# Row selects as one wide comparison a unit, edge values applied while gathered rows are copied

## The edit

The select of a sorted chunk was row-equal times value, one instruction a chunk with both as per-partition scalars. It is now row-equal alone, one instruction a unit with the row broadcast along the columns. The value multiplies the gathered rows instead: the one copy of a unit becomes one multiply of 128 columns a chunk, with the value as per-partition scale.

```diff
             def copy_rows(layer, i, u):
                 t = i * UNITS + unit_at(layer, u)
-                n = len(chunks(u)) * P
                 act.wait_ge(brow_gathered, t + 1)
                 act.wait_ge(bsummed, t + (1 if u == 0 else 0))
-                nc.scalar.copy(brows[:, u % 2, 0:n], brow_ps[:, 0:n]).then_inc(brow_ready, 1)
+                for c, b in enumerate(chunks(u)):
+                    at = slice(c * D, (c + 1) * D)
+                    last = nc.scalar.mul(brows[:, u % 2, at], brow_ps[:, at], bval[:, bass.ds(i * CHUNKS + b, 1)])
+                last.then_inc(brow_ready, 1)
...
             def block_selects(layer, i, u):
                 t = i * UNITS + unit_at(layer, u)
                 dve.wait_ge(bsummed, t + (1 if u == 0 else 0))
-                for c, b in enumerate(chunks(u)):
-                    at = bass.ds(i * CHUNKS + b, 1)
-                    v.tensor_scalar(bsel[:, u % 2, c, :], iota, brow[:, at], bval[:, at], ALU.is_equal, ALU.mult
-                                    ).then_inc(bsel_ready, 1)
+                n, b = len(chunks(u)), chunks(u)[0]
+                v.tensor_tensor(bsel[:, u % 2, 0:n, :], iota.unsqueeze(1).broadcast_to([P, n, W]),
+                                brow[:, bass.ds(i * CHUNKS + b, n)].unsqueeze(2).broadcast_to([P, n, W]), ALU.is_equal
+                                ).then_inc(bsel_ready, n)
```

## The program it belongs to

```python
def spmm(h):
    return jax.ops.segment_sum(adj_val[:, None] * h[adj_col], adj_row, num_segments=N)
h = E
acc = E
for _ in range(LAYERS):          # 2 layers, 200,000 edges, adj_row sorted
    h = _l2norm(spmm(h))
    acc = acc + h
graph_item_embs = acc / (LAYERS + 1)
...
select = W_K * _l2norm(sess_emb)
scores = select @ _l2norm(graph_item_embs).T
```

## The kernel as it stood

| | before |
|---|---|
| time, median of 3 (lowest to highest) | 3074.27 us (3071.09 to 3077.01) |
| profiled execution: time, span | 3077.62 us, 3075.8 us |
| busy: TensorE, VectorE, ScalarE, GpSimd | 2643.0, 2156.4, 1645.5, 2083.2 us |
| first layer, 200 to 1400 us: busy TensorE, VectorE, ScalarE, GpSimd | 1103.93, 976.72, 631.19, 841.12 us |
| second layer, 1500 to 2650 us: the same | 1072.07, 801.56, 741.99, 859.61 us |
| selects, line 1358, 128 columns | x2700, mean 365 ns |
| copies of gathered rows, line 1032 | 512 columns 584 ns, 384 columns 478 ns |
| GpSimd waits for indices, first and second layer stretch | 145.5 us, 21.1 us |

### Its profile

How to read it: one execution, slowest core, us unless ns; L and a number is a source line. 1 busy time by engine, 2 the same in 40 slices (tenths; PEclk the granted TensorE clock), 3 DMA queues, 4 the chain that set the end, 5 groups by cost and what they waited for, 6 DMA issues and landing times.

```text
span 3075.8 us, 99261 instructions
## 1 busy us (share of the span) xinstructions
PE 2643.0 (86%) x36527; PEld 2239.5 (73%) x36528; DVE 2156.4 (70%) x7090; ACT 1645.5 (53%) x3593; POOL 2083.2 (68%) x2040
## 2 busy tenths in 40 slices
PE   4899999999999999998599999999999999716677
PEld 3778888888888888887378887888887888614344
DVE  5788888888788788885357777777776676515555
ACT  1355555555555555556057666666676666513444
POOL 6777776777677676774677777777776777277630
PEclk8899999999899999999599999999999999856778
DMA  7421111112111111111522222222222222188994
GB/s 137 67 55 47 47 47 49 47 47 51 45 47 50 46 48 48 48 48 41 143 54 78 72 65 75 68 72 73 65 74 63 72 74 64 53 89 95 157 151 187
DMA packets 201720, 219.81 MB, mean 71 GB/s; under 512 B 103896, under 2 KB 155186, under 8 KB 201234
## 3 DMA queue, kind: packets, MB, share of 16 engines
q0 software_dynamic: 68224, 146.21, 24.0%
q1 hardware_dynamic: 133010, 67.11, 7.9%
HBM read 168.30 MB, written 44.87 MB: 69 GB/s over the span
## 4 chain that ended last, share of the span: by engine, by line
PE 52%; DVE 15%; POOL 10%; issue 9%; ACT 9%; DMA 3%; DVEq 1%; SPq 0%; ACTq 0%; POOLq 0%
PE py L728 17%; PE win L707 9%; PE win L740 8%; POOL arena L625 7%; PE pt L766 6%; PE py L740 5%; DVE stages L1358 5%; ACT arena L1038 4%; POOL gnat L625 3%; DVE arena L1336 2%; PE pm L717 2%; ACT stages L1032 2%; DVE temps L1400 2%; DMA gnat<-gm_scratch,cidx 2%; ACT temps L1055 1%
## 5 line engine op out<-in xcount | busy, mean ns | idle before, releaser
L625 POOL DMA_INDIRECT arena<-in_L_rec_E,idx_ring x916 | 1007.2, 1100 | 422.2 <-issue 259.7
L1358 DVE TENSOR_SCALAR stages<-arena,stages 128x128 f32<-128x128 f32 x2700 | 769.5, 365 | 499.7 <-PE win L740 292.2
L625 POOL DMA_INDIRECT arena<-h_scratch,idx_ring x916 | 883.0, 964 | 329.7 <-issue 308.6
L728 PE MATMUL py<-gnat,arena 128*32 128x128 f32 x21600 | 767.7, 281 | 88.8 <-ACT arena L1038 76.3
L728 PEld LDWEIGHTS py<-gnat,arena 128*32 128x32 f32 x21600 | 557.5, 111 | 192.6 <-ACT arena L1038 132.8
L1025 ACT ACTIVATE arena<-pm,stages 128x512 f16<-128x512 f32 (+1 forms) x756 | 484.3, 641 | 285.0 <-PE pm L717 250.9
L740 PE MATMUL win<-stages 128*128 128x128 f32 x3600 | 545.3, 293 | 47.9 <-DVE stages L1358 46.9
L1032 ACT COPY stages<-py 128x512 f32<-128x512 f32 (+1 forms) x756 | 407.5, 539 | 295.5 <-PE py L728 228.4
L740 PEld LDWEIGHTS win<-stages 128*128 128x128 f32 x3600 | 449.2, 194 | 153.3 <-issue 129.7
L1336 DVE TENSOR_SCALAR arena<-arena 128x128 f32<-128x128 f32 x1840 | 497.2, 363 | 74.5 <-PE win L707 46.9
L1038 ACT ACTIVATE arena<-arena,stages 128x512 f32<-128x512 f16 (+1 forms) x756 | 513.3, 679 | 0.1
(11 more groups left out here) (213 smaller groups left out, 2215.1 us busy)
## 6 DMA issues: line engine op xcount, KB each, us to landing
scores<-stages SPq DMA_DIRECT2D x24, 768.0 KB, 21.5
arena<-in_L_rec_E,idx_ring POOLq DMA_INDIRECT x916
arena<-h_scratch,idx_ring POOLq DMA_INDIRECT x916
gm_scratch<-temps SPq DMA_DIRECT2D x48, 256.0 KB
h_scratch<-temps SPq DMA_DIRECT2D x24, 256.0 KB, 2.4
small<-in_L_rec_E SPq DMA_DIRECT2D x24, 256.0 KB
scores<-arena SPq DMA_DIRECT2D x8, 768.0 KB, 4.2
arena<-gm_scratch,cidx POOLq DMA_INDIRECT x100, 15.7
```

The lines of the kernel that those rows point to most:

```text
L625: nc.gpsimd.indirect_dma_start(dst, None, src, bass.IndirectOffsetOnAxis(ap=index, axis=0)).then_inc(s, 16)
L728: last = mm(brow_ps[at, c * D:(c + 1) * D], oh[:, c * P + j * TILE:c * P + (j + 1) * TILE], gnat_b[:, min(b % CH * LANES + j, BLK - 1), :] ...
L1358: v.tensor_scalar(bsel[:, u % 2, c, :], iota, brow[:, at], bval[:, at], ALU.is_equal, ALU.mult).then_inc(bsel_ready, 1)
```

## Expected

The prediction took GpSimd's gathers and TensorE, almost level, as the second layer's bound, with ScalarE's copy without slack. Second layer +37 + 15 and first layer +37 - 45 gave about +45 us: 3120 us, range 3065 to 3195.

## Measured

New time over old: 1.0305, so slower.

The changed kernel takes 3169.39 us (3165.53 to 3170.06, four runs) beside 3075.44 us before on the same chip: ratio 1.0305, 95% interval 1.0289 to 1.0321. It is 94 us slower.

A forecast was written before the change was run, and what follows sets the result against it.

The forecast's parts named there:

- Which chain bounds the kernel: Second layer: GpSimd's gathers and TensorE run almost level; ScalarE's copy between row gathers and one-hots has no slack.
- What a multiply costs: ScalarE: four multiplies hold 0.72 us instead of 0.48, three 0.54 instead of 0.37; 378 exposed units cost 75 us.
- What VectorE gives back: First layer: one comparison of 0.69 us replaces four selects in 1.11; 45 of 61 us of TensorE's waits go.
- What the comparison costs GpSimd: Second layer: comparisons delay gather starts 0.12 us on average, 45 us; 15 us counted beside ScalarE's delay.
- The sum: Whole kernel: second layer +37 + 15, first layer +37 - 45, about +45 us; slower at 0.72.

## Afterwards

### Why the time came out as it did

The main cause of the slowdown is ScalarE's multiply with a scale of one value per partition, which holds ScalarE about twice as long as the copy did. It lies on a chain with little or no slack in most units: row gathers, copy out of PSUM, one-hots of the next unit, next row gathers. A unit's copy held ScalarE for 0.48 us (four chunks) or 0.37 (three), its multiplies for 1.02 or 0.77; TensorE's waits for the one-hots rose from 76.3 us to 311.0 us. With one plain copy a unit and everything else as changed (so without the values in the sum), these waits were 76.1 us and the kernel took 2970.9 us, 3% less than the kernel before on its chip.

The runs take the change apart, step by step. Each number is the difference of two kernels that differ in that step, read at the gathers of one profiled execution each. The first, second and last step also compare different chips, on which the kernel before took 3075.4 us (first and last kernel), 3056.4 us (the kernel after the first step) and 3065.7 us (the three others), so they are rough by 10 to 19 us in all:

| step | first layer | second layer |
|---|---|---|
| selects without the value, one a chunk | -67.7 us | -3.0 us |
| one wide comparison a unit instead | -24.7 us | +15.8 us |
| copy split into 128 columns | +7.3 us | +14.1 us |
| per-partition scale on each piece | +38.8 us | +78.8 us |
| its address worked out at run time | +0.8 us | +26.3 us |
| sum | -45.5 us | +132.0 us |

- **Which chain bounds the kernel.** The prediction named ScalarE's copy as the link without slack between the row gathers and the next one-hots. That held: the loss appeared there, as waits of line 728.
- **What a multiply costs.** This step failed. From copies of 512 and 384 columns the prediction took 0.18 us for an instruction of 128 columns, and 75 us in all (the two holds, 0.48 and 0.37 us, would have given 0.15); the scale had no term in it. Plain copies of 128 columns do hold ScalarE for 0.16 us each. A multiply holds it for 0.255 us, 1.02 us for four; it took 368 ns where the copy took 277. An activation of the same size without such an operand took 296 ns in this kernel, one with a bias of one value per partition 369, so it is the operand for the most part and not the kind of instruction. The Trainium skill, "ScalarE: Activation LUTs", section "What ACT_TABLE_LOAD costs", says that each operand of one value per partition adds about 93 ns to an activation; the 91 ns between multiply and copy agree. The prediction also left out the address of that scale, worked out in registers in the second layer's loops: the first multiply started 0.17 us after the row gathers, and 0.07 us with a fixed address. Together ScalarE's half cost 47 us in the first layer and 119 in the second, 166 us in place of 75; by the ratios of the whole kernels, each to the kernel before on its own chip, it was 187. It reached more units, too: TensorE waited for one-hots before 464 of the 756 units, where 378 had been assumed.
- **What VectorE gives back.** The prediction took 45 of the first layer's 61 us of waits, as a cap. This step failed too. VectorE's half alone, with one plain copy a unit, brought 92 us there: 41 us of waits and 51 us of TensorE's own work. What failed is the cap: a wait also cost the work behind it. After waits of 2.65 and 1.26 us TensorE's clock stood at 0.50 for the next 3.7 us of the kernel before; with the waits gone the layer's clock was 1.00 instead of 0.94, and its matmuls took 67 us less. With the wide comparison and one copy it was 0.98, and the clock stood at 0.50 for 34 us of the layer in place of 154. So the gain comes with the shorter selects, not only with a TensorE that ScalarE makes later.
- **What the comparison costs GpSimd.** The mechanism was there, at a third of the size: the prediction worked out 45 us in the second layer and counted 15 of them, as it runs beside ScalarE's delay. With single copies, going from selects per chunk to the wide comparison raised a gather from 962 to 992 ns and the layer by 16 us. In the changed kernel the time doesn't show it: there GpSimd waited 122.5 us for indices in that layer, and with multiplies but selects per chunk the kernel took 3165.7 us, 1.0328 of the kernel before on its chip and no less than the change's 1.0305 within the intervals. So the 15 us counted for the changed kernel did not appear in it; that they are close to the 16 us measured with single copies is luck. The Trainium skill, "SBUF — State Buffer", section "SBUF: two separate sides", says that a VectorE instruction with two SBUF inputs and a GpSimd one that reads SBUF lock a shared port pair against each other, and the second blocks. The first layer of the kernel before agrees in part: 95 of its 916 gathers met a comparison of the sort's within 0.6 us of their start and took 1.65 us on average, 37 of them over 2 us, but 39 of the 95 no more than 1.1.
- **The sum.** Faster or slower was called correctly, and the size was half: +45 us predicted, +94 measured, in a range of 3065 to 3195 us. Two terms were too small with opposite signs, ScalarE's by 91 us and VectorE's by 47, so that the errors partly cancelled.

What stays open is how the first layer's gain in the changed kernel divides between shorter selects and a TensorE that came later: a run with multiplies and the old selects of row and value was not made. Open is also why the kernel with one plain copy and the wide comparison was 27 us shorter after the last gather than the kernel before.

### What to carry to other kernels

A ScalarE instruction that takes a scale or bias of one value per partition is not a copy at the same price (368 and 369 ns here against 277). Where an engine is the link between two stages of another, count its hold by the spacing of such instructions in the trace (0.255 us here against 0.16), not by a line through wider, simpler ones. Work moved from an engine with slack to one on the chain is paid on every unit where the chain has no slack (TensorE waited before 464 of 756), even if the engine's busy share is low (ScalarE was 53% busy).

A wait of TensorE may cost more than its length: look at the granted clock behind it before taking the wait as the cap of a gain.

### What the runs showed of the hardware

- A select of 128 columns with two per-partition scalars took 365 ns on VectorE and 295 to 304 ns with one. By the gathers, leaving out the second brought more in the first layer (68 us) than joining the selects of a unit into one instruction did afterwards (25 us), though that compares different chips.
- With a scale address worked out in registers, the first multiply of a unit came 0.10 us later in the second layer's loops, and the layer took 26 us more, although the register operations take 46 ns each.
- A gather that meets a comparison on VectorE is held in some cases and not in others. In the first layer of the kernel before, 42 of 916 gathers took over 2 us, 37 of them beside the sort's comparisons, while the median stayed at 0.94; the mean over the second layer rose by 30 ns with 378 wide comparisons.
- TensorE's granted clock can make a short wait dear: 17 stretches at 0.50, 154 us in all, went from the first layer with the waits for VectorE, and its matmuls took 67 us less.
